# A second expert routing with transposed logits, a prefix by TensorE, and combining weights read with the token rows

**Trace summary.** The page is one execution under the profiler, slowest core; times in us unless marked ns, Lnnn a source line. Parts: engine busy times, 40 slices in busy tenths (PEclk is TensorE's granted clock), DMA queues, the critical chain, the costliest instruction groups (busy, mean ns, idle before and its releaser), DMA issues. The chain is left out here.

```text
span 1079.9 us, 21058 instructions
## 1 busy us (share of the span) xinstructions
PE 856.3 (79%) x7061; PEld 753.3 (70%) x7061; DVE 693.6 (64%) x1650; ACT 508.5 (47%) x1177; POOL 331.4 (31%) x372
## 2 busy tenths in 40 slices
PE   6879997674888853577999674359999999999994
PEld 5866654673777753576655373259999999999994
DVE  7778981665665534877897386855666656656553
ACT  4516776241443422340777562144655545545452
POOL 3240000001322227720011202824444444444444
PEclk9868999855999886785999955579999999999998
DMA  8745620920443324855551080014434244342223
GB/s 259 217 142 119 124 56 2 340 99 20 132 145 115 108 69 130 186 190 120 113 129 37 26 288 10 1 42 107 96 67 118 44 118 120 61 106 44 40 43 41
DMA packets 79401, 113.95 MB, mean 106 GB/s; under 512 B 10076, under 2 KB 67548, under 8 KB 77020
## 3 DMA queue, kind: packets, MB, share of 16 engines
q1 hardware_dynamic: 64668, 87.81, 28.3%
q0 software_dynamic: 14656, 25.18, 12.0%
HBM read 66.56 MB, written 39.71 MB: 98 GB/s over the span
## 5 line engine op out<-in xcount | busy, mean ns | idle before, releaser
L207 PE MATMUL m1experts_pg<-m1experts_xh,m_gh 128*128 128x256 f32 x616 | 174.2, 283 | 7.8 <-DVE m1experts_xl L1734 4.2
L209 PE MATMUL m1experts_pg<-m1experts_xl,m_gh 128*128 128x256 f32 x616 | 172.5, 280 | 0.0
L208 PE MATMUL m1experts_pg<-m1experts_xh,m_gl 128*128 128x256 f32 x616 | 172.3, 280 | 0.0
L1549 POOL DMA_INDIRECT out<-m1experts_ys,m1experts_sidx x56 | 91.0, 1625 | 121.0 <-DMA out<-m1experts_ys,m1experts_sidx 92.1
L207 PEld LDWEIGHTS m1experts_pg<-m1experts_xh,m_gh 128*128 128x128 f32 x616 | 116.1, 189 | 11.0 <-DVE m1experts_xl L1734 6.0
L209 PEld LDWEIGHTS m1experts_pg<-m1experts_xl,m_gh 128*128 128x128 f32 x616 | 116.3, 189 | 0.0
L208 PEld LDWEIGHTS m1experts_pg<-m1experts_xh,m_gl 128*128 128x128 f32 x616 | 116.3, 189 | 0.0
L1688 ACT ACTIVATE m1experts_sg<-m1experts_pg 128x256 f32<-128x256 f32 x140 | 53.4, 381 | 85.2 <-PE m1experts_pg L209 76.3
L1747 DVE TENSOR_TENSOR m1experts_hl<-m1experts_hf,m1experts_hh 128x256 fp32r<-128x256 f32 x140 | 59.4, 424 | 50.9 <-ACT m1experts_hh L1695 50.9
L685 ACT ACTIVATE a0attend_pT<-a0attend_sT 128x512 f32<-128x512 f32 x128 | 68.5, 603 | 40.7 <-PE a0attend_sT L601 40.6
L685 ACT ACTIVATE a1attend_pT<-a1attend_sT 128x512 f32<-128x512 f32 x128 | 68.5, 603 | 40.2 <-PE a1attend_sT L601 40.2
(11 more groups left out here) (364 smaller groups left out, 2412.9 us busy)
## 6 DMA issues: line engine op xcount, KB each, us to landing
m_graw<-in_gu SPq DMA_DIRECT2D x8, 1344.0 KB, 6.3
placed<-all_zeros SPq DMA_DIRECT2D x2, 3968.0 KB, 20.2
placed<-m0experts_ys SPq DMA_DIRECT2D x20, 256.0 KB, 2.5
m_draw<-in_dn SPq DMA_DIRECT2D x8, 640.0 KB, 7.7
m_graw<-in_gu SPq DMA_DIRECT2D x8, 512.0 KB, 3.7
a0heads_qs<-qh SPq DMA_DIRECT2D x24, 128.0 KB, 3.6
a0heads_ks<-kh SPq DMA_DIRECT2D x24, 128.0 KB, 4.2
a1heads_qs<-qh SPq DMA_DIRECT2D x24, 128.0 KB, 3.3
```

Of the source, the lines that this page charges most:

```text
L207: pe.matmul(out, lh, rh, start=start and a == 0, stop=False)
L208: pe.matmul(out, ll, rh, start=False, stop=False)
L209: last = pe.matmul(out, lh, rl, start=False, stop=stop and a == n - 1)
L1549: pool.indirect_dma_start(out=acc[t % len(acc)], out_offset=bass.IndirectOffsetOnAxis(ap=sidx[:, t:t + 1], axis=0), in_=ys[:, t, :], in_of ...
```

**Starting point.**

| what | us |
|---|---|
| time, median of three runs | 1081.55 |
| profiled execution, time | 1081.72 |
| profiled execution, span | 1079.9 |
| VectorE begins the second `route` | 615.86 |
| last logits copied out of PSUM | 642.5 |
| first instruction after the last product of the actor | 657.47 |
| mask made | 659.80 |
| last instruction of the tables | 704.80 |
| first gather of `experts` issued | 706.33 |

**Task.**

```python
def _L1_ffn_ref(hidden_states, router_w, actor_w1, actor_b1, actor_w2, actor_b2, gate_w, up_w, down_w):
    B, S, H, E, I, MAX_K, A_HID = (2, 512, 256, 8, 672, 6, 50)
    probs = softmax(einsum('bsh,eh->bse', hidden_states, router_w))
    a_h = gelu(einsum('bsh,ah->bsa', hidden_states, actor_w1) + actor_b1)
    actor_logits = clip(einsum('bsa,ka->bsk', a_h, actor_w2) + actor_b2, -30.0, 30.0)
    sampled_k = argmax(actor_logits, axis=-1) + 1
    order = argsort(-probs, axis=-1)
    rank = argsort(order, axis=-1)
    mask = rank < sampled_k[..., None]
    scores = where(mask, probs, 0.0)
    out = zeros_like(hidden_states)
    for e in range(E):
        g = einsum('bsh,ih->bsi', hidden_states, gate_w[e])
        u = einsum('bsh,ih->bsi', hidden_states, up_w[e])
        y = einsum('bsi,hi->bsh', silu(g) * u, down_w[e])
        out = out + scores[..., e:e + 1] * y
    return out
```

**Change tried.** In `route`, the router matrix becomes the stationary operand (50 actor columns, 14 zero columns, 8 router columns, 72 in all), four tiles are multiplied at once, and logits and actor columns come out transposed. The router's part is transposed back, 16 times; the gelu reads the transposed actor part with the bias on the partition, and its result goes straight into the second product. The mask is bf16. The prefix over the tiles is accumulated in PSUM: tile t's mask is multiplied with ones and added to the counts of all later tiles. The combining weights are no longer packed into tables: `W` is stored in HBM as 8 more columns of each row (`rows` of this stage is 264 wide), rows are stored in four parts, and the weights arrive with the gather. In `experts` VectorE copies each pair's 8 weights per slot into `share`, and a gather waits until the copy of the pair that last held the buffer is done.

```diff
-KINDS = 5
+KINDS = 2
...
-def route(nc, tag, x_sb, ident, tables, weights, rows, acc, router, actor=None):
+def route(nc, tag, x_sb, ident, tables, weights, rows, acc, router, actor):
...
@@ sync
-                sp.wait_ge(xn_made, NT)
-                sp.dma_start(rows.rearrange("(n p) d -> p n d", p=P), xn[:]).then_inc(rows_out, 16)
+                places = rows.rearrange("(n p) d -> p n d", p=P)
+                for g in range(GROUPS):
+                    sp.wait_ge(xn_made, QUAD * (g + 1))
+                    quad = slice(QUAD * g, QUAD * (g + 1))
+                    sp.dma_start(places[:, quad, 0:D], xn[:, quad, :]).then_inc(rows_out, 16)
                 weights.load(sp, 1)
+                sp.wait_ge(w_made, 1)
+                sp.dma_start(places[:, :, D:D + NE], W[:]).then_inc(rows_out, 16)
...
@@ gpsimd
-                pool.wait_ge(parts_ready, 2)
-                for t in range(0, NT, 2):
-                    for n in range(3):
-                        pool.tensor_tensor(kind[:, t:t + 2, :, 2 + n, :], hot_hi[:, t:t + 2],
-                                           bc(piece[n][:, t:t + 2].unsqueeze(3), [P, 2, NE, HI]), ALU.mult).then_inc(weight_made, 1)
...
@@ scalar
+                for g in range(GROUPS + 1):
+                    if g < GROUPS:
+                        if g + 1 < GROUPS:
+                            norm.root(act, g + 1)
+                        act.wait_ge(t_mm, g + 1)
+                        wait(act, h_mm, g - 1)
+                        for c in range(FC):
+                            act.activation(xt[g % 2][:, c, :], pt[g % 2][:, c, :], ACT.Copy).then_inc(xt_out, 1)
+                    if g >= 1:
+                        act.wait_ge(h_mm, g)
+                        act.activation(hidden[:, QUAD * (g - 1):QUAD * g, :], pa[:], ACT.Copy).then_inc(h_out, 1)
+                    if g >= 1:
+                        for c in range(weights.NC)[2 * g - 2:2 * g if g < GROUPS else weights.NC]:
+                            weights.high(act, 0, c)
                 act.wait_ge(to_exp, 1)
                 act.activation(V[:], V[:], ACT.Exp).then_inc(from_exp, 1)
-                if actor:
-                    act.wait_ge(a_in, 1)
-                    act.activation(ag[:], ah[:], ACT.Gelu_apprx_tanh).then_inc(a_act, 1)
-                    for g in range(4):
-                        act.wait_ge(a_mm, g + 1)
-                        act.activation(at[:, 4 * g:4 * g + 4, :], pa[g % 2][0:A], ACT.Copy).then_inc(a_out, 1)
+                act.wait_ge(w_in, 64)
+                act.activation(at[:], hidden[0:A], ACT.Gelu_apprx_tanh, bias=b1[:, 0:1]).then_inc(a_act, 1)
...
@@ tensor
+                for g in range(GROUPS + 1):
+                    if g < GROUPS:
+                        wait(pe, xt_out, FC * (g - 1))
+                        for t in range(QUAD):
+                            pe.wait_ge(xn_made, QUAD * g + t + 1)
+                            for c in range(FC):
+                                last = pe.transpose(pt[g % 2][:, c, t * P:(t + 1) * P],
+                                                    xn[:, QUAD * g + t, c * P:(c + 1) * P], ident[:])
+                        last.then_inc(t_mm, 1)
+                    if g >= 1:
+                        pe.wait_ge(xt_out, FC * g)
+                        wait(pe, h_out, g - 1)
+                        for c in range(FC):
+                            last = pe.matmul(pa[:].rearrange("r q t -> r (q t)"), rw[:, c, :], xt[(g - 1) % 2][:, c, :],
+                                             start=(c == 0), stop=(c == FC - 1))
+                        last.then_inc(h_mm, 1)
+                pe.wait_ge(h_out, GROUPS)
+                for t in range(NT):
+                    last = pe.transpose(lg[:, t, :], hidden[64:R, t, :], ident[64:R, 64:R])
+                last.then_inc(l_mm, 1)
+                pe.wait_ge(a_act, 1)
+                for t in range(NT):
+                    last = pe.matmul(pk[:, AK * t:AK * t + AK], at[:, t, :], w2[:], start=True, stop=True)
+                last.then_inc(a2_mm, 1)
...
-                pe.matmul(pcount[:, 0, :, :], tril[:], M[:], start=True, stop=True)
-                pe.matmul(pcount[:, 1, :, :], allone[:], M[:], start=True, stop=True).then_inc(counted, 1)
+                pe.matmul(pcount[:, 0:NT, :], tril[:], M[:], start=True, stop=False, skip_group_check=True)
+                for t in range(NT):
+                    last = pe.matmul(pcount[:, t + 1:NT + 1, :], allone[:],
+                                     bc(M[:, t, :].unsqueeze(1), [P, NT - t, NE]), start=False, stop=(t == NT - 1),
+                                     skip_group_check=True)
+                last.then_inc(counted, 1)
...
@@ vector
-                do(dve.tensor_copy(piece[0][:], W[:]))
-                do(dve.tensor_tensor(rest[0][:], W[:], piece[0][:], ALU.subtract))
-                do(dve.tensor_copy(piece[1][:], rest[0][:]))
-                do(dve.tensor_tensor(piece[2][:], rest[0][:], piece[1][:], ALU.subtract))
...
-                do(dve.tensor_copy(cum[0][:], pcount[:, 1, :, :]))
-                src = 0
-                for d in (1, 2, 4, 8):
-                    a, b = cum[src], cum[1 - src]
-                    do(dve.tensor_copy(b[:, 0:d, :], a[:, 0:d, :]))
-                    do(dve.tensor_tensor(b[:, d:NT, :], a[:, d:NT, :], a[:, 0:NT - d, :], ALU.add))
-                    src = 1 - src
-                incl = cum[src]
-                do(dve.tensor_copy(cnt[:], incl[:, NT - 1, :]))
-
-                do(dve.tensor_copy(slot[:, 0:1, :], pcount[:, 0, 0:1, :]))
-                do(dve.tensor_tensor(slot[:, 1:NT, :], pcount[:, 0, 1:NT, :], incl[:, 0:NT - 1, :], ALU.add))
-                do(dve.tensor_scalar(slot[:], slot[:], 1.0, None, ALU.add))
-                do(dve.tensor_tensor(slot[:], slot[:], M[:], ALU.mult))
+                do(dve.scalar_tensor_tensor(out=slot[:], in0=pcount[:, 0:NT, :], scalar=1.0, in1=M[:],
+                                            op0=ALU.add, op1=ALU.mult))
...
@@ experts
-        xg = m.sb("xg", [P, 2, D])
+        xg = m.sb("xg", [P, 2, D if plain else D + NE])
+        share = None if plain else m.sb("share", [P, COLS // 2 + NE, 2, NE])
+        shared = m.sem("shared")
...
                 def gather(q, k):
 
+                    if not (isinstance(q, int) and q == 0):
+                        settle(shared, q)
...
+                def keep(q):
+
+                    dve.wait_ge(gathered, 32 * q + 32)
+                    dve.tensor_copy(share[:, bass.ds(q, 1)].squeeze(1), xg[:, :, D:D + NE]).then_inc(shared, 1)
+
...
-                        dve.tensor_scalar(ys[:, t, :], py[:, t, :], tables.weight[:, bass.ds(2 * q + t, 1)], None,
+                        dve.tensor_scalar(ys[:, t, :], py[:, t, :], share[:, bass.ds(q, 1), t, e], None,
                                           ALU.mult).then_inc(y_out, 1)
...
                         low(q, c)
+                        if c == NC - 2:
+                            keep(q + 1)
                     xlow(q + 1)
-                    weigh(q)
+                    weigh(e, q)
```

More of the change, by code:

```diff
@@ L802, in __init__ @@
         self.scatter = m.sb("scatter_rows", [P, PAD_COLS], I32)
-        self.weight = m.sb("slot_weight", [P, PAD_COLS])
         self.pairs = m.sb("pairs", [P, 3, NE], I32)
-def route(nc, tag, x_sb, ident, tables, weights, rows, acc, router, actor=None):
-    A = actor["w1n"] if actor else 0
-    R = NE + A
+def route(nc, tag, x_sb, ident, tables, weights, rows, acc, router, actor):
+    A = actor["w1n"]
+    R = 64 + NE
+    QUAD = NT // GROUPS
     with Mem(nc, tag) as m:
@@ L814, in route @@
         xn = m.sb("xn", [P, NT, D])
-        xt = [m.sb(f"xt{u}", [P, FC, P]) for u in range(2)]
+        xt = [m.sb(f"xt{u}", [P, FC, QUAD * P]) for u in range(2)]
         rw = m.sb("rw", [P, FC, R])
-        lg = m.sb("lg", [P, NT, R])
+        hidden = m.sb("hidden", [R, NT, P])
         ahead = m.sb("ahead", [P, NT, NE, NE])
@@ L820, in route @@
         W = m.sb("w", [P, NT, NE])
-        M = m.sb("mask", [P, NT, NE])
+        M = m.sb("mask", [P, NT, NE], BF16)
         rank = m.sb("rank", [P, NT, NE])
@@ L824, in route @@
         tot = m.sb("tot", [P, NT])
-        cum = [m.sb(f"cum{n}", [P, NT, NE]) for n in range(2)]
         slot = m.sb("slot", [P, NT, NE])
@@ L831, in route @@
         before = m.sb("before", [P, NE, NE])
-        tril = m.sb("tril", [P, P])
-        allone = m.sb("allone", [P, P])
+        tril = m.sb("tril", [P, P], BF16)
+        allone = m.sb("allone", [P, P], BF16)
         lanes = m.sb("lanes", [P, P])
@@ L838, in route @@
         hot_hi = m.sb("hot_hi", [P, NT, NE, HI], BF16)
-        rest = [m.sb(f"rest{n}", [P, NT, NE]) for n in range(2)]
-        piece = [m.sb(f"piece{n}", [P, NT, NE], BF16) for n in range(3)]
         kind = m.sb("kind", [P, NT, NE, KINDS, HI], BF16)
@@ L844, in route @@
         rowf = m.sb("rowf", [P, PAD_COLS])
-        pt = [m.ps(f"pt{u}", [P, 512]) for u in range(2)]
```

(104 more changed lines are left out.)

24 lines of the change are left out of this document (removed).

**Outcome.** The edit saved 1.3% of the run time.

The changed kernel takes 1067.07 us (median of 20 runs, 1064.11 to 1079.87) against 1081.51 us (1077.56 to 1089.04) for the kernel before on the same chips. The ratio is 0.9871, with a 95% interval of 0.9847 to 0.9894: about 14 us faster. The profiled execution took 1066.57 us, with a span of 1064.8 us. The busy shares are PE 79%, DVE 64%, ACT 47%, POOL 28%.

What follows compares the result with a forecast made beforehand. The prediction took the serial chain over TensorE, ScalarE and VectorE between second attention and last experts as the bound. Saving 14 us behind the mask, losing 2.5 in front and 1 in the experts, 10.5 us net, gave 1071 us, range 1064 to 1078.

Steps and rivals of the forecast that it cites:

- GpSimd slows VectorE: Behind the mask: without GpSimd's products of weights, 16 comparisons near 1.2 us and quicker small instructions, about 8 us saved.
- The prefix as 17 small matmuls: Behind the mask: matmuls and one fused instruction replace copies and shifted adds, prefix about 0.3 us later than counts, 3 us saved.
- TensorE no longer waits for GpSimd behind the last comparison: At the end of the tables: TensorE ends 2.4 us behind the last comparison, and 1.7 us of these go.
- smaller copies: Behind the mask: smaller copies give 1 us.
- The front loses 2.5 us: Ahead of the mask: logits some 5 to 6 us later, partly repaid behind the gelu; net 2.5 us lost.
- What had been said of the second half: Ahead of the mask: gelu about 2 us, transposes and copies before the last product gone, 16 products left at 7.2 us.
- The experts lose 1 us: Last experts: one more small VectorE copy for each of 28 pairs and a gather waiting for it, 1 us in all.
- The way to the other side: Last experts: copy and gather delay each pair's inputs 0.5 us, 14 us in all, ending at 1085 us; slower given 0.04.

**Why the prediction was right in its total, and where its steps missed.**

The forecast was 1071 us, between 1064 and 1078; the measured time is 1067.07 us against 1081.51 before. **The main cause of the gain is the work behind the mask, 15.1 us of the serial chain (from 45.8 to 30.8 us, mask to first gather's index), and the largest part of it, 8.1 us, is that GpSimd no longer multiplies beside VectorE's one-hot comparisons.** The routing lies between two stages, the experts can't start before its tables stand, and so its microseconds came out of the total.

- *GpSimd slows VectorE; without it the 16 comparisons fall from 1.63 to near 1.22 us and the small instructions among them speed up, 8 us together.* Right: first to last comparison went from 26.93 to 18.84 us. With 18 of the 24 multiplications put back on GpSimd, their results unread, the comparisons beside them took 1.63 us again, first to last comparison 25.5 us, and the kernel 1072.64 us, 5.6 us more.
- *The prefix as 17 small matmuls saves 3 us.* Right, with 3.6 us: mask to first comparison went from 9.09 to 5.51 us. The forecast took the table matmuls as 0.09 us apart and so had the prefix 0.3 us later than the counts; those matmuls started about 0.067 us apart, and the prefix stood 1.6 us behind the mask, as the counts had.
- *TensorE no longer waits for GpSimd behind the last comparison, 1.7 us; smaller copies, 1 us.* Right: TensorE ended 2.4 us behind the last comparison and now ends 0.5 us behind it, and the copies gave 1.0 us.
- *The front loses 2.5 us, since the logits come 5 to 6 us later.* This step failed, even in its sign. The logits came 1.4 us earlier (641.24 against 642.63 us), and the front took 4.6 us less. The forecast gives no sum for its 5 to 6 us. The runs showed two pieces of work shorter than the old rows would have them. The clock stood at 2.4 GHz from 627.5 to 644.5 us, so that a group's long products took 1.88 us and not the 2.63 of the first, which began at half. And the transposes, of 8 rows and 8 columns, took 1.15 us for all 16, where eight transposes of the old second half had taken 1.91 us at the half clock. How the miss divides between clock and shape stays open: no run had the new layout at the half clock throughout, and in a run of it where the clock rose 2.7 us later (630.2 us) the front took 37.0 us all the same. What had been said of the second half held: gelu 2.00 us for "about 2", products 6.99 us for 7.2. With the old front put back, the clock stayed at half there and the front took 41.1 us, 4.1 us more; 3.4 of these lay behind the logits, where the old layout has its 16 transposes and four copies, and 0.7 ahead of them.
- *The experts lose 1 us by a small copy for each pair and a gather that waits for it.* The mechanism was priced well: without copies and wait the stretch was 1.6 us shorter. But the stage lost 4.9 us, and the larger cause was not in the sum at all, the place of the tiles: the new ones pushed the moving operands of TensorE's matmuls up by 4096 bytes in each partition, and the matmuls of this stage came 1.6 ns further apart on average, 4.3 us in sum. An unused tile of 4672 bytes in the kernel before, and nothing else, cost 4.9 us (1084.97 against 1080.03). The changed kernel with its operands at their old addresses took 1061.55 us, in four runs. So the change would have been worth 18.5 us (a ratio of 0.982) and gave up about 5.5 of them by where its tiles lie; the spacing in the trace accounts for 4.3. Another 1.4 us in the trace came with the first pair, for which the clock became full 3 us later; that delay differed from run to run (the first pair took 11.7 to 13.2 us), with kernels of either front and either place of tiles on both sides.
- *The way to the other side: each pair's inputs 0.5 us late, 1085 us.* It did not happen. GpSimd did wait for the copies (31.2 us in all), but TensorE waited for gathered rows only once, at the start (9.9 us, 10.9 before).

The two misses, 7.1 us too dark in the front and 3.9 us too bright in the experts, partly cancelled, and with 1 us more than forecast behind the mask the total lay 4 us under the forecast. That it came so near is in part luck.

The waits of the last experts in the changed kernel (who waited for whom, total us, times, longest) show the last point, GpSimd's new wait and TensorE's single one:

```profile
POOL m1experts_gidx L1472 <- DVE m1experts_share L1711: 31.2, 17, 11.4
...
POOL m1experts_sidx L1485 <- DVE m1experts_ys L1718: 15.3, 16, 1.1
...
PE m1experts_px L1553 <- DMA m1experts_xg<-rows,m1experts_gidx: 9.9, 1, 9.9
```

**What to carry to other kernels.**

An engine off the critical path can slow the one on it, here from 1.22 to 1.63 us an instruction: if an instruction's minimum and median differ, look for what ran beside the slow ones, and count that as a gain of taking it away. Don't price new TensorE work at the clock of the old trace alone when the change alters what TensorE does there (a group's products of 512 columns took 2.63 us at half and 1.88 us at full); give the sum at both levels. And when a change adds or drops a tile ahead of a stage's matmul operands, compare the spacing of the same matmuls in both traces, and try the new tile behind the operands: here the order of two allocations was worth 5.5 us.

**What the runs showed of the hardware.**

- The place of operands in SBUF changes TensorE's pace. Same instructions, same clock, no waits: 116.04 ns from one 256-column matmul to the next on average with the split inputs at byte 121056 of each partition, 117.5 to 117.7 ns with them at 125152 or 125728. In single pairs the spacing of the gate and up products took nearly only a few values: 113.4 or 117.8 ns at the old place, 118.7 or 120 ns at the new ones. Six kernels at the two new places and two at the old one agree. In the kernel with only an unused tile added, the weights kept their place, so it is not theirs. Which of the tiles behind the gathered rows matters, and by what rule of the address, wasn't tried and stays open.
- GpSimd's bf16 multiplications stretched VectorE's comparisons from 1.22 to 1.63 us, and integer and float instructions on 8 elements a partition from 0.17 to 0.54 us. Some of these small ones read a single tensor; by which way they are slowed wasn't tried.
- TensorE's granted clock went with the layout of the routing: at half from TensorE's first work in it to the experts in the four kernels with products of 58 columns for each tile, full for 13.6 to 17.1 us of it in the four with products of 512 columns. At half the first group of these took 2.63 us, at full a later one 1.88 us. Before the rise TensorE had been busy 5.2 of 13.7 us.
